# DLRM tower on one core: weights requested two at a time, and the pair dots of two tiles ahead of the first layers

### Which function is being tuned?

```python
# B = 512 samples, D = 128, 26 tables; pairs = 27*26/2 = 351
e = stack([tbl_f[ids[:, f]] for f in range(26)], axis=1)      # (512, 26, 128)
combined = concatenate([e, r_dense_x[:, None, :]], axis=1)    # (512, 27, 128)
z = einsum('bfd,bgd->bfg', combined, combined)[:, TRIU_I, TRIU_J]   # (512, 351)
h = concatenate([z, r_dense_x], axis=1)                       # (512, 479)
h = maximum(h @ W_top1 + b_top1, 0)                           # W_top1 (479, 512)
h = maximum(h @ W_top2 + b_top2, 0)                           # W_top2 (512, 256)
y = h @ W_top3                                                # (512, 1)
```

### Which lines change?

SyncE requests piece c of the first weights only when piece c-2 has landed. The rows of `x_rows` are requested behind all the weight pieces instead of behind the first two, and the second weights once the last piece of the first has landed. `b2` is no longer broadcast over 128 partitions and added by VectorE: one row of it is multiplied with a row of ones on TensorE as the first product of every second layer. `dense_t` is requested behind the third one-hot table instead of ahead of it. The order of steps is new: the dots of tiles 0 and 1 both stand ahead of the first layer of tile 0, each second layer follows its own turn, and the second layer of tile 2 and the last transposes stand ahead of the dots of tile 3.

```diff
--- before.py
+++ after.py
@@ -97,6 +97,12 @@
     def weights(c):
         return [("weights_hi", c), ("weights_lo", c)]
 
+    def layer1(t, beside):
+        for n in range(len(L1_PARTS)):
+            steps.append(("layer1", t, n))
+            for step in beside[n]:
+                take(1) if step == "take" else steps.append(step)
+
     def dots(t, beside):
 
         for m in range(len(SPANS[t])):
@@ -107,37 +113,34 @@
 
     for i in range(N_HOT):
         steps.append(("hot", i))
-
         if i == 3:
             steps.append(("x_slot", 0))
         steps.append(("hot_slot", i))
         take(1 if i >= 1 else 0)
+
+    dots(0, [[], []])
+    steps.extend(weights(0) + weights(1))
+    take(2)
+    dots(1, [weights(2), weights(3)])
+    steps.extend(weights(4) + weights(5))
+    layer1(0, [[], [], weights(6), []])
+    steps.extend([("turn", 0)])
     take(1)
-    steps.append(("pads", 0))
-    dots(0, [weights(0) + weights(1), ["take"] + weights(2) + weights(3)])
-    steps.extend(weights(4) + weights(5) + weights(6))
+    steps.append(("layer2", 0))
+    layer1(1, [["take"], ["take"], [], []])
+    steps.append(("turn", 1))
     take(1)
-    steps.extend([("layer1", 0, 0), ("layer1", 0, 1)])
-    take(1)
-    steps.extend([("layer1", 0, 2), ("layer1", 0, 3)])
-    dots(1, [[("turn", 0), "take"], []])
-    steps.append(("layer2", 0))
-    take(1)
-    steps.extend([("layer1", 1, 0), ("layer1", 1, 1)])
-    take(1)
-    steps.extend([("layer1", 1, 2), ("layer1", 1, 3)])
-    dots(2, [[("turn", 1), "take"], []])
     steps.append(("layer2", 1))
     take(1)
-    steps.extend([("layer1", 2, 0), ("layer1", 2, 1)])
+    dots(2, [[], []])
     take(1)
-    steps.append(("layer1", 2, 2))
+    layer1(2, [[], [], ["take"], []])
+    steps.append(("turn", 2))
     take(1)
-    steps.append(("layer1", 2, 3))
-    take(2)
-    steps.append(("turn", 2))
+    steps.append(("layer2", 2))
+    take(len(transposes))
     dots(3, [[], [], []])
-    return steps + [("layer2", 2), ("last_layer1", 0), ("last_layer1", 1), ("last_turn", 0), ("last_bias", 0),
+    return steps + [("last_layer1", 0), ("last_layer1", 1), ("last_turn", 0), ("last_bias", 0),
                     ("last_turn", 1), ("last_layer2", 0), ("last_layer2", 1), ("y_rows", 0)]
 
 
...
...
@@ -301,28 +303,30 @@
                     sp.dma_start(table_raw[lo:hi, i % TABLE_RING, 0:n], src[lo:hi, :]
                                  ).then_inc(table_in[i % TABLE_RING], 16)
 
-            for i in range(TABLE_RING):
+            for i in range(N_HOT):
                 load_hot(i)
-            sp.dma_start(x_t[:], dense_t).then_inc(x_in, 16)
-            for i in range(TABLE_RING, N_HOT):
-                load_hot(i)
+                if i == TABLE_RING:
+                    sp.dma_start(x_t[:], dense_t).then_inc(x_in, 16)
 
             def load_weights(chunks):
+
                 for c in chunks:
+                    if c >= 2:
+                        sp.wait_ge(w1_in[c - 2], 16)
                     sp.dma_start(w1_raw[:, W_PLACES[c], :], w_pairs[:, c * H1:(c + 1) * H1]).then_inc(w1_in[c], 16)
 
             sp.wait_ge(table_in[(N_HOT - 1) % TABLE_RING], 32 * ((N_HOT - 1) // TABLE_RING + 1))
             load_weights([0, 1])
-            for q in range(QUADS):
-                sp.dma_start(pairs[(q + 1) * QUAD - SPARE:(q + 1) * QUAD], x_rows[q]).then_inc(x_rows_in, 16)
             sp.wait_ge(table_lo_done, tables_split(N_HOT - 1))
             load_weights([2, 3])
             sp.wait_ge(table_lo_done, tables_split(N_HOT))
             load_weights([4, 5, 6])
+            for q in range(QUADS):
+                sp.dma_start(pairs[(q + 1) * QUAD - SPARE:(q + 1) * QUAD], x_rows[q]).then_inc(x_rows_in, 16)
+            sp.wait_ge(w1_in[QCOLS - 1], 16)
             sp.dma_start(w2_sb[:], w2.rearrange("(c p) n -> p c n", p=P)).then_inc(w2_in, 16)
-            sp.dma_start(b2_b[:], b2.partition_broadcast(P).rearrange("p o n -> p (o n)")).then_inc(b2_in, 16)
+            sp.dma_start(b2_row[:], b2).then_inc(b2_in, 16)
             sp.dma_start(w3_b[:], w3.partition_broadcast(P).rearrange("p o n -> p (o n)")).then_inc(w3_in, 16)
-
             sp.wait_ge(y_rows_done, 1)
             sp.dma_start(out.rearrange("(t p) o -> t (p o)", p=P), y_rows[:]).then_inc(y_out, 16)
             sp.wait_ge(y_out, 16)
@@ -456,6 +460,7 @@
                                       table_hi[:, i % TABLE_RING, lo:hi].bitcast(f32),
                                       ALU.subtract).then_inc(table_lo_done, 1)
 
+            dve.memset(one[:], 1.0).then_inc(one_done, 1)
             dve.wait_ge(rows_numbered, len(row_numbers))
             for step in STEPS:
                 kind, i = step[0], step[1]
@@ -485,10 +490,6 @@
                         dve.tensor_tensor(pairs_lo[:, i % 2, lo:hi, :], pairs[:, i, lo:hi, :],
                                           pairs_hi[:, i % 2, lo:hi, :].bitcast(f32),
                                           ALU.subtract).then_inc(pairs_lo_done, 1)
-                elif kind == "pads":
-
-
-                    dve.memset(one[:], 1.0).then_inc(one_done, 1)
                 elif kind == "weights_lo":
 
                     dve.wait_ge(w1_hi_done, i + 1)
@@ -503,14 +504,11 @@
                 elif kind == "layer2":
 
                     if i == 0:
-                        dve.wait_ge(b2_in, 16)
                         dve.wait_ge(w3_in, 16)
                     dve.wait_ge(h2_full, i + 1)
                     if i >= 1:
                         dve.wait_ge(y_done, i)
-                    dve.tensor_tensor(h2[:], ht_bank[:, 0:H2], b2_b[:], ALU.add).then_inc(h2_done, 1)
-                    dve.wait_ge(h2_done, i + 1)
-                    dve.scalar_tensor_tensor(out=h2_w3[:], in0=h2[:], scalar=0.0, in1=w3_b[:], op0=ALU.max,
+                    dve.scalar_tensor_tensor(out=h2_w3[:], in0=ht_bank[:, 0:H2], scalar=0.0, in1=w3_b[:], op0=ALU.max,
                                              op1=ALU.mult, accum_out=y[:, i:i + 1]).then_inc(y_done, 1)
                 elif kind == "last_turn":
 
@@ -625,7 +623,7 @@
 
                     pe.wait_ge(h1_done, i + 1)
                     if i >= 1:
-                        pe.wait_ge(h2_done, i)
+                        pe.wait_ge(y_done, i)
                     for c in range(H1 // P):
                         last = pe.transpose(ht_bank[:, c * P:(c + 1) * P], h1[:, i % 2, c * P:(c + 1) * P], ident[:])
                     last.then_inc(h1t_full, 1)
@@ -644,17 +642,18 @@
                 elif kind == "layer2":
                     if i == 0:
                         pe.wait_ge(w2_in, 16)
+                        pe.wait_ge(b2_in, 16)
+                        pe.wait_ge(one_done, 1)
                     pe.wait_ge(h1t_done, i + 1)
+                    pe.matmul(ht_bank[:, 0:H2], one[:], b2_row[:], start=True, stop=False)
                     for c in range(H1 // P):
                         last = pe.matmul(ht_bank[:, 0:H2], h1_t[:, i % 2, c * P:(c + 1) * P], w2_sb[:, c, :],
-                                         start=(c == 0), stop=(c == H1 // P - 1))
+                                         start=False, stop=(c == H1 // P - 1))
                     last.then_inc(h2_full, 1)
                 elif kind == "last_bias":
 
-                    pe.wait_ge(h2_done, TILES - 1)
-                    pe.wait_ge(one_done, 1)
-                    pe.wait_ge(b2_in, 16)
-                    pe.matmul(ht_bank[:, 0:H2], one[:], b2_b[0:1, :], start=True, stop=False)
+                    pe.wait_ge(y_done, TILES - 1)
+                    pe.matmul(ht_bank[:, 0:H2], one[:], b2_row[:], start=True, stop=False)
                 elif kind == "last_layer2":
 
                     pe.wait_ge(h1t_done, TILES + i)
```

More of the change, by code:

```diff
@@ L186, in dlrm_kernel @@
         w2_sb = sb("w2_sb", [P, H1 // P, H2])
-        b2_b = sb("b2_b", [P, H2])
+        b2_row = sb("b2_row", [1, H2])
         w3_b = sb("w3_b", [P, H2])
@@ L190, in dlrm_kernel @@
         h1_t = sb("h1_t", [P, 2, H1])
-        h2 = sb("h2", [P, H2])
         h2_w3 = sb("h2_w3", [P, H2])
@@ L230, in dlrm_kernel @@
         h1_full, h1_done, h1t_full, h1t_done = sem("h1_full"), sem("h1_done"), sem("h1t_full"), sem("h1t_done")
-        h2_full, h2_done, y_done = sem("h2_full"), sem("h2_done"), sem("y_done")
+        h2_full, y_done = sem("h2_full"), sem("y_done")
         one_done = sem("one_done")
```

### What did one profiled run look like?

One profiled execution on the slowest core, in us unless ns is written; L12 is line 12 of the kernel. 1 busy time (PEld: TensorE's weight loads), 2 busy tenths in 40 slices (PEclk: granted clock), 3 DMA queues, 4 the chain that ended last, 5 costly groups with the idle time before them and its releaser, 6 DMA issues.

```text
span 131.7 us, 3462 instructions
## 1 busy us (share of the span) xinstructions
PE 100.8 (77%) x1426; PEld 80.2 (61%) x1426; DVE 72.6 (55%) x186; ACT 72.8 (55%) x161; POOL 75.1 (57%) x76
## 2 busy tenths in 40 slices
PE   4939949989869697915244799879988983479992
PEld 4927728658648475814243477758766863368980
DVE  0284959977966969300546840786078502876022
ACT  4253369699578777441538931785178440882110
POOL 4778887788887988777787878777740000000000
PEclk9985999999999999996867779999999999955999
DMA  4899857768777639999941212122120000000000
GB/s 60 184 268 223 198 154 169 140 200 194 115 226 170 183 98 215 116 86 303 305 132 42 60 45 60 45 65 60 45 60 5 0 0 5 7 0 7 0 0 1
DMA packets 6916, 13.98 MB, mean 106 GB/s; under 512 B 1742, under 2 KB 3639, under 8 KB 6876
## 3 DMA queue, kind: packets, MB, share of 16 engines
q1 hardware_dynamic: 4724, 9.30, 29.9%
q0 software_dynamic: 2176, 4.46, 15.4%
HBM read 13.75 MB, written 0.00 MB: 104 GB/s over the span
## 4 chain that ended last, share of the span: by engine, by line
PE 35%; POOL 28%; issue 15%; DMA 11%; DVE 7%; ACT 3%; ACTq 0%
POOL gathered L348 28%; PE dot_span L604 9%; DMA gathered<-tbl,idx 9%; DVE pairs L281 6%; PE h_bank L545 5%; PE h_bank L549 5%; PE h_bank L546 5%; PE ht_bank L649 3%; PE slot_bank L584 2%; DMA idx<-ids 1%; PE ht_bank L662 1%; PE ht_bank L630 1%; ACT w_hi L432 1%; ACT pairs_hi L427 1%; PE slot_bank L549 1%
## 5 line engine op out<-in xcount | busy, mean ns | idle before, releaser
L348 POOL DMA_INDIRECT gathered<-tbl,idx x68 | 74.2, 1091 | 21.5 <-issue 20.1
L281 DVE COPY pairs<-dot_span 26x112 f32<-26x112 f32 (+1 forms) x72 | 18.2, 253 | 26.3 <-PE dot_span L604 25.3
L471 DVE TENSOR_SCALAR one_hot<-hot_ids_b,row_numbers 125x512 fp32r<-125x512 int16 x67 | 27.4, 480 | 5.8 <-DMA hot_ids_b<-hot_ids 5.8
L417 ACT ACTIVATE pairs<-dot_span 26x112 f32<-26x112 f32 (+1 forms) x72 | 17.8, 247 | 12.2 <-PE dot_span L604 11.4
L604 PE MATMUL dot_span<-combined_t 128*26 128x26 f32 x1024 | 13.6, 200 | 9.9 <-issue 9.7
L569 PE MATMUL h_bank<-one_hot,table_hi 125*128 125x512 f32 x42 | 18.1, 432 | 4.0 <-DVE table_lo L455 2.2
L604 PEld LDWEIGHTS dot_span<-combined_t 128*26 128x26 f32 x1024 | 11.7, 112 | 12.7 <-issue 12.1
L571 PE MATMUL h_bank<-one_hot,table_lo 125*128 125x512 f32 x42 | 17.4, 414 | 0.0
L569 PE MATMUL ht_bank<-one_hot,table_hi 125*128 125x512 f32 x34 | 14.0, 411 | 4.3 <-ACT one_hot L378 4.3
L410 ACT ACTIVATE combined_t<-slot_bank 128x512 f32<-128x512 f32 (+2 forms) x24 | 11.8, 510 | 9.4 <-PE slot_bank L584 9.3
L455 DVE TENSOR_TENSOR table_lo<-arrivals,table_hi 125x1024 fp32r<-125x1024 f32 (+2 forms) x10 | 11.6, 1171 | 9.7 <-ACT table_hi L361 7.3
(11 more groups left out here) (56 smaller groups left out, 115.2 us busy)
## 6 DMA issues: line engine op xcount, KB each, us to landing
arrivals<-tbl SPq DMA_DIRECT2D x7, 448.0 KB
arrivals<-w_pairs SPq DMA_DIRECT2D x7, 256.0 KB, 11.7
hot_ids_b<-hot_ids SPq DMA_DIRECT2D x9, 125.0 KB
arrivals<-tbl SPq DMA_DIRECT2D x2, 560.0 KB
gathered<-tbl,idx POOLq DMA_INDIRECT x68, 4.6
w_sb<-w SPq DMA_DIRECT2D x1, 512.0 KB, 16.6
arrivals<-tbl SPq DMA_DIRECT2D x7, 52.0 KB
pairs<-x_rows SPq DMA_DIRECT2D x4, 84.0 KB
```

The lines of the kernel that those rows point to most:

```text
L281: last = copy(pairs[q * QUAD:q * QUAD + COLS, t, :, j * QUAD + k0:j * QUAD + k1], src)
L348: pool.indirect_dma_start(gathered[:, t % GATHER_RING, n, :], None, tables[GATHERED[n]], bass.IndirectOffsetOnAxis(ap=idx[:, at:at + 1], a ...
L417: move_dots(lambda d, a: act.activation(d, a, ACT.Copy), i, m, (2, 3)).then_inc(moved_act, 1)
L471: dve.tensor_scalar(one_hot[:, n % HOT_RING, :], hot_ids_b[:, i % IDB_RING, :], row_numbers[CHUNKS[i]][:, c:c + 1], None, ALU.is_equal).th ...
```

### How long did it take before?

| what | before |
|---|---|
| time of the profiled execution | 133.56 us |
| its span in the trace | 131.7 us |
| PE / PEld busy | 100.8 us (77%) / 80.2 us (61%) |
| DVE / ACT / POOL busy | 72.6 / 72.8 / 75.1 us |
| granted clock 60 to 70, 70 to 80, 80 to 110, 110 to 120 us | 0.69, 0.80, 1.00, 0.75 |
| DMA share 50 to 60, 60 to 70, 70 to 80 us | 1.02, 0.74, 0.21 |
| PE idle ahead of the pair dots, put down to "issue" | 9.7 us in 5 places |
| weight pieces: requested, median to landing | 47.3 to 51.8 us, 11.7 us |
| x_rows requested | 48.2 to 49.5 us |
| last gather issued by POOL | 96.5 us |
| first layer of tile 1, its transposes among it | 88.8 to 94.2 us |
| second layer of tile 1 on PE (8 matmuls) | 99.11 to 101.1 us |
| last h2_w3 (end of the tile work) | 129.4 us |

### What was expected?

TensorE's ordered steps from the dots of tile 0 set the end. The dots of tile 3 come 4.5 us later, the tail shrinks 1 to 2 us, gaps count nothing net: +3 us, so 135.3 us, range 129.5 to 139.5.

### Faster or slower?

Run time went up by 14.0%.

The changed kernel took 152.42 us (median of four, 149.98 to 153.94) beside 132.16 us of the kernel before on the same chip: a ratio of 1.140, 95% interval 1.129 to 1.151; here and below, where nothing else is said, a ratio is of the undisturbed executions alone, so it differs a little from that of the medians. The change made the kernel 18 to 20 us slower.

What follows compares the result with a forecast made beforehand.

Steps and rivals of the forecast that it cites:

- the mechanism of the slowdown: TensorE's ordered steps: the new order costs hiding, leaving unfilled waits, so the dots of tile 3 start 4.5 us later.
- the 22.9 of before: Time following the start of the dots of tile 3 in the old kernel; forecast to get 1 to 2 us shorter.
- issue gaps counted as nothing net: Stops of 4.16 and 1.98 us inside back-to-back dots: tile 0's should shrink, tiles 1 and 2 may gain some.
- each first layer at 5.4 us: Two first layers after tile 0's, 10.8 us together in the 33.8 us path to the dots of tile 3.
- 33.8 us to the dots of tile 3: From tile 0's first layer end: layers, dots, unfilled waits and transposes, 10.8 + 3.6 + 6.6 + 6.0 + 2.8 + 4.
- The single waits: Unfilled TensorE waits: 2.0 us ahead of every second layer, 2.8 us for move and split behind tile 2's dots.
- The serial chain of ScalarE: Two spans, three pairs_hi, two weight pieces, three slot copies precede the dots of tile 1, at about 67.3 us.
- The early start: Dots of tile 0 need only the last one-hot slot, written by 57.3 us, and start 4 us earlier.

### Why was the prediction wrong?

The forecast was 135.3 us, with 139.5 as the upper end; measured were 152.42 us. The direction was right, and so was the mechanism of the slowdown (the new order takes cover away from TensorE's waits). The size was some 17 us short, because the forecast laid out the path without the stops for instructions and at full clock.

**The main cause of the slowdown.** The new order of steps puts work that depends on VectorE and ScalarE directly behind the work that feeds them, so TensorE stands idle where it had other products to do. With all transfers requested as before and only the order of steps and the product for b2 new, the kernel took 148.32 us, 1.122 of the kernel before (1.111 to 1.134), where the whole change made 1.140: some 16 us. In the tile work of that kernel TensorE waited 17.4 us for VectorE and ScalarE, against 4.5 us before, and was spared the wait of 4.1 us for gathered rows; its issue gaps at the dots were 9.5 us in all, against 9.7. The product for b2 is the small part of it: 0.7 us of matmuls in each of three second layers. The loss is spread: the first half of the order alone (the dots of tiles 0 and 1 together ahead of the first layer, the second layer of tile 0 straight behind its turn) took 136.41 to 141.02 us, 1.026 to 1.052 of the kernel before, the second half alone (bare dots of tile 2, second layers ahead of the next dots) 1.053.

**Where the forecast went short.** The prediction's own path, laid beside the profiled execution (all in us; the forecast's span is 131.7 + 3 = 134.7, the measured one 152.1; the last stage forecast is the 22.9 of before less 1.5):

| stretch | forecast | measured | difference |
|---|---|---|---|
| start of the dots of tile 0 | 57.3 | 60.2 | +2.9 |
| to the dots of tile 1 | 10.0 | 19.7 | +9.7 |
| to the end of the first layer of tile 0 | 12.2 | 13.7 | +1.5 |
| to the dots of tile 3 | 33.8 | 37.9 | +4.1 |
| to the end | 21.4 | 20.5 | -0.9 |

**The step that failed most: issue gaps counted as nothing net.** The prediction saw that TensorE stops inside back-to-back dots (4.16 and 1.98 us before), and booked no cost for them, expecting the one in tile 0 to shrink since fewer transfers would be under way. It grew to 9.51 us, and that is nearly all of the +9.7 above. There is a slip in the "nothing net" too: the 10 us to the dots of tile 1 were added up from ScalarE's work with no gap in them at all, while the time of before, to which the sum was compared, holds 4.16 us of it. So even an unchanged gap would have made the forecast 4 us too low; with the old requests, where the gap was 4.95 us, the same stretch took 14.9 us.

The gap ends after a block of TensorE's own instructions has come over the same DMA engines: in the changed kernel the block was moved at 69.0 us and TensorE went on at 71.58 us. The share of time in which the DMA engines were busy did fall from 50 to 60 us (0.74 after 1.02), but x_rows and the second weights were now requested from 56.6 to 60.3 us, exactly ahead of the dots of tile 0. With x_rows alone requested early again the gap was 3.61 us and the kernel 147.16 us, 1.115 of the kernel before (1.106 to 1.125). In the bare dots of tile 2 a gap of 1.75 us stood where 0.40 us had stood. In all the gaps grew from 9.7 to 13.8 us, 0.8 of it ahead of the first dot.

**The clock was left out of the sum.** The prediction took each first layer at 5.4 us, a length read at full clock. In the bare dots of tile 2 TensorE stopped for 1.75 us and behind them for 2.23 us; then the granted clock was 0.50, which is 1.2 GHz, from 117 to 121 us, and the first layer of tile 2 lasted from 117.0 to 125.3 us, 7.9 us without the transposes among it. Waits of 0.4 to 0.7 us, as before the second layers of tiles 0 and 1, left the clock at 1.00. By the mean granted clock the span held 131.7 x 2 x (1 - 0.922) = 20.5 us at the lower level before and 152.1 x 2 x (1 - 0.877) = 37.4 us after. With the new order and the old requests, filling three waits with transposes that nobody reads raised the mean clock from 0.872 to 0.917 and brought the time from 1.122 (1.111 to 1.134) to 1.098 (1.088 to 1.108) of the kernel before, though TensorE did more work. So of the loss some 3 us hang on the clock, as a consequence of the waits. The Trainium skill, "TensorE: Matmul & The Clock Gate", section "Part 1: The HAM clock gate (the "warmup" mystery)", has it that the default clock is 1.2 GHz and activity releases it. The filled run agrees: the clock then stayed at 1.00 from 95 us to its end at 143.9 us.

**The stage behind the first layer of tile 0.** Forecast 33.8 us to the dots of tile 3, measured 37.9 us. The single waits were sized well: 2.1 to 2.2 us from the end of each first layer to its second layer (2.0 forecast), 2.8 us for move and split behind the dots of tile 2 (2.8 forecast). What is missing is mostly the lower clock, 2.5 us in the first layer of tile 2, and 0.7 us in the dots of tile 2, which took 4.3 us with their gap of 1.75 us instead of 3.6.

**The stage ahead of it.** The serial chain of ScalarE (two moves, split, two weight pieces, slot copies) was right: it was read as some 10 us from the start of the dots of tile 0 to those of tile 1. In the changed kernel it took 79.94 - 60.22 = 19.7 us, of which 9.5 are the gap.

**The early start did not come.** The dots of tile 0 were to begin at 57.3 us, for the wait of 4.09 us for gathered rows went away. They began at 60.2 us. TensorE waited 3.5 us for a one-hot block until 45.5 us, behind a table for which ScalarE had waited 2.7 us. All five kernels with the new first half began their dots at 58.0 to 60.2 us. With the old order and only the requests new they began at 55.9 us. What delays the lookups in the five is not settled: they share the new row of b2, its buffers and the earlier memset, and no run takes these apart.

**The requests on their own** were near to neutral: on the old order they made 1.013 (1.003 to 1.023). The gathered rows came in time, and the instruction block late: the gap was 10.06 us.

### What carries over to other kernels?

Before grouping steps of one kind, write down for each what TensorE does while the other engines move, split or turn the result; here waits of 0.3 to 4.4 us each, with what they did to the clock, cost some 16 us. When a path is added up from the lengths of its steps, carry over the stops that the old path had, or the sum drops them unseen. A run of short matmuls uses up instructions faster than the other work of this kernel, and a burst of bulk transfers ahead of it can hold up the next block: moving transfers off one wait may put them under another. Whether they do no harm under long matmuls was not tried. For a stage that follows a new wait, give the length at the lower clock as well: here 7.9 us instead of 5.4 for one first layer.

### What did the runs show of the hardware?

The fetch of TensorE's instructions is a plain wait in a stream of bare 26-column matmuls. A stop cost 1.7 to 2.8 us without other transfers, 3.6 to 5.5 us in the dots of tile 0 when x_rows had been through before them, and 9.5 to 10.1 us when x_rows were requested last; nothing in the list of waits but "issue" tells of it, and the line of queue q8 (packets of 16,384 bytes) in a short stretch of the transfers does. From the start of that packet to the next dot it was 2.2 to 2.9 us at every stop of the eight traces longer than 0.7 us but one (3.2 us), with and without a burst; what a burst lengthens is the time until the packet begins. Without other transfers the packet began within 0.7 us of the moment at which TensorE stopped (109.48 us against 109.93 in the kernel before), in the burst of the changed kernel 6.9 us after it.

In such a burst the DMA engines were full at 107 GB/s, less than half of the 278 GB/s that nearly full engines gave at another time. Small packets are stretched in it: those of 1,024 bytes took 173 ns (median) from 60 to 64 us and 258 ns from 64 to 67 us in the changed kernel, and 54 ns from 67 to 69 us. The Trainium skill, "DMA: Bandwidth & Descriptors", section "Queues, rings and completion order", says that each DMA engine takes turns between the queues it has work for and changes only at the end of a packet, by which it means a group of descriptors. A small fetch that has to sit out large packets of others would fit this, and the packets of x_rows of 14,336 bytes took about 2 us each in the burst. No run here changed their size, and the last of them began 5.3 us before the block was moved, so they need not be the whole of it.
